# One-head attention of layers 2 and 3: the transposes of a unit's probabilities issued ahead of the previous unit's value products

### What does this kernel compute?

```python
att = jnp.einsum('bsd,btd->bst', Q, K) * scale
att = att + beta_risk * phi_risk + beta_prio * phi_prio - beta_impl * phi_impl
w = jax.nn.softmax(att, axis=-1)
return jnp.einsum('bst,btd->bsd', w, V)
```

```python
attn = jax.nn.softmax(jnp.einsum('bqd,bkd->bqk', q, k) * scale, axis=-1)
e0 = jnp.einsum('bqk,bkd->bqd', attn, v) @ Wo
```

### What was edited?

Probabilities turned (high and low) and the attention's output get two buffers, taken in turn. TensorE issues, for each unit n: the scores of unit n+2 (n+3 with phi), the transposes of unit n+1, the value products of unit n. The transposes now wait for the low half of the unit before, since the PSUM tile that they fill stays single; score products wait for the reader of their PSUM buffer. On DVE, the phi addition and the maximum of the next unit come ahead of the low half of this one, and a unit's output is added one round later. ACT keeps its order and gets waits for the buffers.

```diff
@@ -1868,13 +1868,14 @@
             return [sb(f"{name}{i}", shape, dt) for i in range(2)]
 
         probs = two("probs", [P, SC])
-        pT_hi, pT_lo = sb("pT_hi", [P, KT, P], F32R), sb("pT_lo", [P, KT, P], F32R)
+        pT_hi, pT_lo = two("pT_hi", [P, KT, P], F32R), two("pT_lo", [P, KT, P], F32R)
         neg_max, total, inverse = two("neg_max", [P, 1]), two("total", [P, 1]), two("inverse", [P, 1])
         if phi is not None:
             phi_sb, biased = two("phi", [P, SC]), sb("biased", [P, SC])
         scores = ctx.enter_context(nc.psum_tensor(f"scores_{tag}", [P, 2, SC], F32))
         turned = ctx.enter_context(nc.psum_tensor(f"turned_p_{tag}", [P, KT, P], F32))
-        out = ctx.enter_context(nc.psum_tensor(f"attn_out_{tag}", [P, D], F32, ))
+        out = ctx.enter_context(nc.psum_tensor(f"attn_out_{tag}", [P, 2, 512], F32))
+        AHEAD = 3 if phi is not None else 2
 
         def sem(name):
             return g.sem(f"{name}_{tag}")
@@ -1882,7 +1883,7 @@
         scores_done, max_done, exp_done = sem("scores_done"), sem("max_done"), sem("exp_done")
         turned_done, pT_hi_done, pT_lo_done, out_done = sem("turned_p_done"), sem("pT_hi_done"), sem("pT_lo_done"), sem("attn_out_done")
         phi_loaded, phi_read = [sem("phi_loaded0"), sem("phi_loaded1")], sem("phi_read")
-        dve_steps = sem("attend_steps")
+        dve_steps, inverted, added = sem("attend_steps"), sem("inverted"), sem("added")
 
         with nc.Block() as block:
             @block.sync
@@ -1897,7 +1898,10 @@
 
             @block.tensor
             def _(pe):
-                def take_scores(n, b):
+                def take_scores(n):
+                    b = n % B
+                    if n >= B:
+                        pe.wait_ge(phi_read if phi is not None else exp_done, n - B + 1)
                     q = slice(b * S + n // B * P, b * S + (n // B + 1) * P)
                     for h in range(2):
                         s = slice(b * SC + h * 512, b * SC + (h + 1) * 512)
@@ -1906,35 +1910,50 @@
                                        (g.kT_hi[:, k, s], g.kT_lo[:, k, s]), k == 0, k == KC - 1)
                     last.then_inc(scores_done, 1)
 
-                def period(n, b, more):
+                def turn(n):
                     pe.wait_ge(exp_done, n + 1)
+                    if n > 0:
+                        pe.wait_ge(pT_lo_done, n)
                     for t in range(KT):
-                        last = pe.transpose(turned[:, t, :], probs[b][:, t * P:(t + 1) * P], g.ident[:, :])
+                        last = pe.transpose(turned[:, t, :], probs[n % 2][:, t * P:(t + 1) * P], g.ident[:, :])
                     last.then_inc(turned_done, 1)
-                    if more:
-                        take_scores(n + 2, b)
+
+                def weigh_values(n):
+                    b, s = n % B, n % 2
                     pe.wait_ge(pT_hi_done, n + 1)
                     pe.wait_ge(pT_lo_done, n + 1)
+                    if n > 1:
+                        pe.wait_ge(added, n - 1)
                     for t in range(KT):
-                        last = mm3(pe, out[:, :], (pT_hi[:, t, :], pT_lo[:, t, :]),
+                        last = mm3(pe, out[:, s, 0:D], (pT_hi[s][:, t, :], pT_lo[s][:, t, :]),
                                    (g.v_hi[:, b * KT + t, :], g.v_lo[:, b * KT + t, :]), t == 0, t == KT - 1)
                     last.then_inc(out_done, 1)
 
-                take_scores(0, 0)
-                take_scores(1, 1)
+                for n in range(AHEAD):
+                    take_scores(n)
+                turn(0)
                 for n in range(NU):
-                    period(n, n % B, n + 2 < NU)
+                    if n + AHEAD < NU:
+                        take_scores(n + AHEAD)
+                    if n + 1 < NU:
+                        turn(n + 1)
+                    weigh_values(n)
 
             @block.scalar
             def _(act):
                 def exponentials(n, b):
                     act.wait_ge(max_done, n + 1)
+                    if n >= 2:
+                        act.wait_ge(turned_done, n - 1)
+                        act.wait_ge(inverted, n - 1)
                     src = biased[:, :] if phi is not None else scores[:, b, :]
                     act.activation(probs[b][:, :], src, ACT.Exp, bias=neg_max[b][:, :], scale=SCALE, accum_out=total[b][:, :]).then_inc(exp_done, 1)
 
                 def period(n, b, more):
                     act.wait_ge(turned_done, n + 1)
-                    act.activation(pT_hi[:, :, :], turned[:, :, :], ACT.Copy).then_inc(pT_hi_done, 1)
+                    if n >= 2:
+                        act.wait_ge(out_done, n - 1)
+                    act.activation(pT_hi[n % 2][:, :, :], turned[:, :, :], ACT.Copy).then_inc(pT_hi_done, 1)
                     if more:
                         exponentials(n + 1, 1 - b)
 
@@ -1962,19 +1981,24 @@
                         own.link(dve.tensor_reduce(neg_max[b][:, :], scores[:, b, :], X, ALU.max))
                     dve.tensor_scalar(neg_max[b][:, :], neg_max[b][:, :], -SCALE, None, ALU.mult).then_inc(max_done, 1)
 
-                def period(n, b, i, more, uses):
-                    if more:
-                        add_phi(n + 1, 1 - b, uses)
+                def low(n):
                     dve.wait_ge(pT_hi_done, n + 1)
-                    dve.tensor_tensor(pT_lo[:, :, :], turned[:, :, :], f32(pT_hi[:, :, :]), ALU.subtract).then_inc(pT_lo_done, 1)
-                    if more:
-                        maximum(n + 1, 1 - b)
-                    own.link(dve.reciprocal(inverse[b][:, :], total[b][:, :]))
+                    dve.tensor_tensor(pT_lo[n % 2][:, :, :], turned[:, :, :], f32(pT_hi[n % 2][:, :, :]), ALU.subtract).then_inc(pT_lo_done, 1)
+
+                def invert(n):
+                    b = n % B
+                    dve.wait_ge(exp_done, n + 1)
+                    dve.reciprocal(inverse[b][:, :], total[b][:, :]).then_inc(inverted, 1)
                     if share is not None:
+                        dve.wait_ge(inverted, n + 1)
                         own.link(dve.tensor_tensor(inverse[b][:, :], inverse[b][:, :], share[:, b:b + 1], ALU.mult))
+
+                def add_output(n):
+                    c = n % B * 4 + n // B
+                    dve.wait_ge(inverted, n + 1)
                     dve.wait_ge(out_done, n + 1)
-                    c = b * 4 + i
-                    own.link(dve.scalar_tensor_tensor(g.x[:, c, :], out[:, :], inverse[b][:, :], g.x[:, c, :], ALU.mult, ALU.add))
+                    dve.scalar_tensor_tensor(g.x[:, c, :], out[:, n % 2, 0:D], inverse[n % B][:, :], g.x[:, c, :], ALU.mult, ALU.add).then_inc(added, 1)
+                    dve.wait_ge(added, n + 1)
                     take_stats(dve, g, (c,))
 
                 if phi is not None:
@@ -1982,7 +2006,14 @@
                 add_phi(0, 0, 1)
                 maximum(0, 0)
                 for n in range(NU):
-                    period(n, n % B, n // B, n + 1 < NU, (n + 1) // B + 1)
+                    if n + 1 < NU:
+                        add_phi(n + 1, (n + 1) % B, (n + 1) // B + 1)
+                        maximum(n + 1, (n + 1) % B)
+                    low(n)
+                    if n > 0:
+                        add_output(n - 1)
+                    invert(n)
+                add_output(NU - 1)
 
 
 NB2 = T * TOP2 // P + E2 - 1
```

### What did one profiled run look like?

How to read it: one execution, slowest core, us unless ns; L and a number is a source line. 1 busy time by engine, 2 the same in 40 slices (tenths; PEclk the granted TensorE clock), 3 DMA queues, 4 the chain that set the end, 5 groups by cost and what they waited for, 6 DMA issues and landing times. The chain is left out here.

```text
span 1505.9 us, 24593 instructions
## 1 busy us (share of the span) xinstructions
PE 1392.6 (92%) x8330; PEld 1113.3 (74%) x8330; DVE 890.2 (59%) x1708; ACT 688.2 (46%) x1118; POOL 378.8 (25%) x388
## 2 busy tenths in 40 slices
PE   5899999599999999999999899999978988997894
PEld 4544444488888888888888777888867876786783
DVE  6788886645555555545554843444455647655555
ACT  5266667243444344334433255555543344454431
POOL 2111224211222122212221322333340035633100
PEclk9799999789999999999999999999999969999996
DMA  7711210211111111111110013555532133433000
GB/s 246 240 33 35 75 44 19 74 38 62 42 42 49 56 42 42 53 51 42 42 61 8 15 42 77 140 146 143 139 91 96 57 107 106 133 104 100 24 1 28
DMA packets 66105, 110.95 MB, mean 74 GB/s; under 512 B 12635, under 2 KB 41821, under 8 KB 65149
## 3 DMA queue, kind: packets, MB, share of 16 engines
q1 hardware_dynamic: 64173, 105.03, 23.7%
q0 software_dynamic: 1872, 5.13, 0.9%
HBM read 91.00 MB, written 19.07 MB: 73 GB/s over the span
## 5 line engine op out<-in xcount | busy, mean ns | idle before, releaser
L1269 DVE TENSOR_TENSOR hidden_l<-silu_l,up_l 128x512 f32<-128x512 f32 x128 | 88.0, 688 | 219.8 <-ACT silu_l L1207 219.8
L1207 ACT ACTIVATE silu_l<-gate_l 128x512 f32<-128x512 f32 x128 | 76.6, 599 | 308.7 <-PE up_l L76 308.7
L834 DVE TENSOR_REDUCE maxima<-a_scores 128x1 f32<-128x512 f32 x256 | 164.4, 683 | 36.0 <-PE a_scores L787 33.9
L812 ACT ACTIVATE probs<-b_scores 128x1024 f32<-128x1024 f32 x128 | 131.1, 1024 | 69.0 <-PE b_scores L748 67.7
L1240 POOL TENSOR_TENSOR gu_lo_l<-gu_raw_l,gu_hi_l 128x1024 fp32r<-128x1024 f32 x31 | 74.4, 2398 | 298.6 <-ACT gu_hi_l L1199 298.6
L76 PE MATMUL out_l<-dn_hi_l,h_lo_l 128*128 128x256 f32 x512 | 144.9, 283 | 0.0
L75 PE MATMUL out_l<-dn_lo_l,h_hi_l 128*128 128x256 f32 x512 | 144.9, 283 | 0.0
L74 PE MATMUL out_l<-dn_hi_l,h_hi_l 128*128 128x256 f32 x512 | 144.7, 283 | 0.0
L1293 DVE SCALAR_TENSOR_TENSOR x_sb<-out_l,cw,x_sb 128x256 f32<-128x256 f32 x256 | 109.0, 478 | 22.4 <-PE out_l L76 18.1
L1275 DVE TENSOR_TENSOR h_lo_l<-hidden_l,h_hi_l 128x512 fp32r<-128x512 f32 x128 | 102.0, 797 | 3.2
L74 PE MATMUL gate_l<-xnT_hi_n,gu_hi_l 128*128 128x512 f32 x256 | 101.2, 395 | 2.2 <-DVE xnT_lo_n L191 2.2
(11 more groups left out here) (531 smaller groups left out, 3558.7 us busy)
## 6 DMA issues: line engine op xcount, KB each, us to landing
gu_raw_l<-w_units SPq DMA_DIRECT2D x32, 512.0 KB, 4.1
spread_l<-cw_rows SPq DMA_DIRECT2D x64, 256.0 KB, 3.8
dn_raw_l<-w_units SPq DMA_DIRECT2D x32, 256.0 KB, 2.6
k_stack<-k_stacks SPq DMA_DIRECT2D x8, 768.0 KB, 5.8
staged_l<-w_experts SPq DMA_DIRECT2D x24, 256.0 KB, 2.7
up_raw_l<-w SPq DMA_DIRECT2D x40, 128.5 KB, 3.4
dn_raw_l<-w SPq DMA_DIRECT2D x40, 128.0 KB, 2.0
phi_a<-fside SPq DMA_DIRECT2D x8, 512.0 KB, 3.2
```

Source lines behind the costliest of these rows:

```text
L812: act.activation(probs[u % 4][:, :, :], b_scores[:, u % 2, :, :], ACT.Exp, scale=SCALE).then_inc(exp_done, 1)
L834: dve.tensor_reduce(maxima[k // 16][:, i // 2, i % 2:i % 2 + 1], a_scores[:, (AU * r + k) % A_BANKS, :], X, ALU.max).then_inc(a_read, 1)
L1207: act.activation(silu[:, q % 2, :], gate[:, q % 2, :], ACT.Silu).then_inc(silu_done, 1)
L1269: dve.tensor_tensor(hidden[:, q % 2, :], silu[:, q % 2, :], up[:, q % 2, :], ALU.mult).then_inc(hidden_done, 1)
```

### What were the times without the change?

| | |
|---|---|
| median of 3 runs (lowest, highest) | 1503.28 us (1502.14, 1510.9) |
| the profiled execution: time, span | 1507.71 us, 1505.9 us |
| mean granted TensorE clock | 0.953 |
| busy: PE, PEld | 1392.6 us (92%), 1113.3 us (74%) |
| busy: DVE, ACT, POOL | 890.2 us (59%), 688.2 us (46%), 378.8 us (25%) |
| first scores to last value product, layer 2 | about 1145.7 to 1213 us of the span |
| the same, layer 3 | about 1421.9 to 1483 us of the span |

### Faster or slower?

New time over old: 0.9863, so faster.

| | before | after |
|---|---|---|
| median of 4 runs (lowest, highest) | 1506.78 us (1502.14, 1510.9) | 1486.86 us (1486.03, 1489.07) |
| ratio, 95% interval | | 0.9863 (0.9839 to 0.9887) |
| span of the profiled execution | 1505.9 us | 1485.7 us |
| mean granted TensorE clock | 0.953 | 0.962 |

The ratio is 20.6 us of 1506.78 us (17.0 to 24.3 by the interval). The forecast of 1483 us started from 1503.28 us, the median of before at that time, so it stood for 20.3 us.

A forecast was written before the change was run, and what follows sets the result against it. TensorE was taken to set the pace in both attentions, with gains at the edges and in the clock: 8.5, 2.7, 1.5 and 8 us made 20.7 us saved, so 1483 us was likeliest, within 1476 to 1494 us.

The forecast's parts named there:

- TensorE sets the pace inside the loops: Middle of both attention loops: TensorE hardly idles, and a unit's DVE and ACT work hides behind its products.
- The rival that was named: Both attentions: transposes stall 1.5 us in each of 14 units; 21 us cancel the gain, 1504 us (within 1%: 0.28).
- the added semaphore waits: Waits added by the change: they find their events long past; no time was counted for them.
- The four waits at the last two units of each layer: TensorE's waits for the low half of the transposed probabilities, 10.1 us, go; 1.5 us left for layer 2's last exponential: 8.5 saved.
- A third set of scores in the wait at the start of layer 2: 2.8 us of score work moves into the 3.9 us wait for the first exponentials; some 2.7 us saved.
- Short waits in the other units: Some 2.5 us of idle weight loads of value products beyond the four tail waits; 1.5 us counted as saved.
- The clock, 8 us: Granted clock falls to half around the waits in layers 2 and 3; without them 8 us saved; staying low, about 1491 us.

### Why was the prediction right, and where it leant on one execution?

The change brought 20.6 us (ratio 0.9863, 0.9839 to 0.9887), and 20.3 us were forecast. The main cause is that TensorE waits some 11 us less in the two attentions (14.0 us of waits became 2.9; the first profiles of the two kernels), since a unit's copies (its transposed probabilities, copied by ACT as the high half and subtracted by DVE for the low half) now run behind the value products of the unit before. The second is the clock that these waits lowered: without them the same products take less time, by 3 to 9 us in the profiles, depending on the execution. That 20.3 us came so near to 20.6 is in part luck, as two terms of the sum were too large and the size of the clock's was read from one execution.

- **That TensorE sets the pace inside the loops, and DVE and ACT hide behind it: right.** In the middle of the loops a unit took 6.62 us in layer 2 and 6.49 us in layer 3 before, 6.51 and 6.45 us after. The rival that was named, stalls of 1.5 us in each of 14 units because the transposes now wait for the low half before them and for the next exponentials, shows in one unit only, by 1.3 us. That the added semaphore waits would find their events long past held but for this one and the one at the start of layer 2, below.
- **The four waits at the last two units of each layer, with 1.5 us left over: right.** 10.1 us went, and 1.33 us came, in layer 2, for the last unit's exponentials: 8.8 us saved where 8.5 were counted. That the place of the transposes does this, and not the second buffers or the earlier scores that came with it, was tried: with the value products put back ahead of the transposes, and all else as changed, five waits of 2.5 us were there again (12.2 us) and the kernel took 0.9974 of before (0.9956 to 0.9991).
- **A third set of scores in the wait at the start of layer 2, 2.7 us: less.** The wait of 3.9 us became 1.4 and 0.2 us, 2.3 us saved; in a second pair of profiles 3.5 us became 1.9 and 0.2, 1.3 us saved. The third set needs the PSUM buffer of the first, which the first phi addition has to read before, and that addition waits for phi's load: 3.2 us in the kernel before, where the forecast named the exponentials alone. Over the profiles of all runs it began 4.7 to 6.3 us after layer 2's first score product, so what is left of the wait changes with it (0.4 us in the profile with the value products put back ahead of the transposes, 1.9 us in the second one of the changed kernel). Loading phi ahead of the attention was not tried. With two sets ahead instead of three the kernel took 0.9902 of before (0.988 to 0.9923), and layer 2's attention 60.6 us instead of 56.7: with the clock behind it, the third set was worth 3.9 us.
- **Short waits in the other units, 1.5 us: this term was too large.** Between units the time fell by 0.11 us in layer 2 and 0.04 us in layer 3, so about 0.9 us over six units each (0.7 and 0.2). The 2.5 us that the forecast started from were idle time of weight loads, which run ahead of their matmuls; only part of such a gap reaches the matmuls.
- **The clock, 8 us: the mechanism is right, the size is that of one execution.** In the first pair of profiles the matmuls' busy time in the two stretches fell by 9.6 us, of which 0.9 us are the short waits. In a second pair, of the same two kernels, it fell by 4.2 us: the kernel before had the same waits, but of the four ahead of value products only the first was followed by the lower clock this time. Measured alone, with products that nobody reads put into the five waits of the kernel before and nothing else touched, the clock stayed at 1.00 in layer 2 (0.90 in the kernel before) and the time fell by 5.4 us (2.9 to 7.8; 0.9964 of before). So the clock gives some 3 to 9 us from profile to profile, and 5.4 us where it was timed by itself; the forecast read 8 from the one trace it had. The Trainium skill, "TensorE: Matmul & The Clock Gate", section "Part 1: The HAM clock gate", says that the array's clock has just two states, half and full. The traces agree: but for the moments of change, value products are either 0.21 or 0.12 us apart.

Waits, short waits and the clock as measured alone make 17.4 us (11.1, 0.9 and 5.4), inside the interval of 17.0 to 24.3 us. The granted clocks of the timed executions suggest that the rest is clock too: the span times what the mean granted clock lacks to 1 averages 68.0 us over the 21 executions of the kernel before (mean clock 0.955), 60.1 us over the ten with filled waits and 57.6 us over the four of the changed kernel (0.961). By this estimate, which also counts the lower clock where TensorE idles, some 10 us of the change may be clock, and 8 us of what filling the waits brought; how much exactly stays open.

Taken apart, the third set with the buffers and DVE's new order, but the old place of the transposes, gave 3.9 us (0.9974); all but the third set gave 14.8 us (0.9902); the whole gave 20.6 us: the place of the transposes is the larger part by far. Whether one buffer for the turned probabilities would have been enough wasn't tried.

### What carries over to other kernels?

A software pipeline that is full in its middle can still stand idle at its ends: look at the first and the last two rounds, where the work that hid a chain of copies is missing, ask which copy or load comes last there, and put the next unit's producer ahead of this unit's consumer. A wait of TensorE costs itself and, in some executions, the half clock behind it; take that second part from more than one profile (here 4 and 10 us of busy time for the same 10 to 11 us of idle time). Take idle matmul time, not idle weight-load time, for the size of a wait.

### What was not expected of the hardware?

Waits of one length are not always followed by the same clock. Of the four waits of 2.5 us at the ends of the layers, the first profile of the kernel before shows the half clock behind each; the second profile shows it behind the first alone, and the full one behind layer 2's last and around both of layer 3's. The 21 timed executions of this kernel differ in the same way: the ten fastest (up to 1508.83 us) have a mean granted clock of 0.956 to 0.958, the eleven slowest (from 1509.59 us) one of 0.951 to 0.955. Each of the four waits stands behind eight transposes, about 1 us; whether these count as work for the clock was not tried. Layer 3's first scores come behind a wait of 2.8 us that no kernel here changes: the first profile of the changed kernel has them at the full clock (its whole stretch at 1.00), the second at 0.74 over 6.5 us, which cost some 1.6 us (53.7 us busy against 52.1). The Trainium skill, "TensorE: Matmul & The Clock Gate", section "Part 1: The HAM clock gate", says of the start of a kernel that the same kernel has different numbers of matmuls at the lower clock from run to run. The two profiles of each kernel here show the like behind waits in its course.
